# First attention layer: where the next main weights stand on the load queue, and between which weight splits the experts' pieces are prepared

### Which function is being tuned?

```python
def _L0_mix_ref(x, W_qkv, gamma, beta, W_out, b_out):
    qkv = x @ W_qkv                       # (1250,1024) @ (1024,3072)
    q, k, v = (split_heads(t) for t in jnp.split(qkv, 3, axis=-1))   # 16 heads of 64
    attn = jax.nn.relu(jnp.einsum('bhid,bhjd->bhij', q, k) * SCALE)
    out = jnp.einsum('bhij,bhjd->bhid', attn, v)
...
def _L1_ffn_ref(input, Wg, W1, b1, W2, b2):      # W1 (8,1024,256), W2 (8,256,1024)
    h = jax.nn.relu(jnp.einsum('ebsd,edh->ebsh', xm, W1) + b1[:, None, None, :])
    y = jnp.einsum('ebsh,ehd->ebsd', h, W2) + b2[:, None, None, :]
...
x = x + _L0_gnn_ref(xn, edge_index, L0_gnn_W, L0_gnn_b) + _L0_mix_ref(xn[None], ...)[0]
...
x = x + _L1_ffn_ref(_layernorm(x, axis=-1)[None], ...)[0]
```

### What was edited?

The pieces are no longer dealt in near-equal sevenths (9 after each of slots 3, 5, 6, 8, 9 and 11, and 10 after slot 12) but 0 after slot 3, then 8, 10, 7, 11 and 12 after slots 5, 6, 8, 9 and 11, and 16 after slot 12. On the queue, load 3 stands ahead of the loop; in each round the load of the following slot is issued right behind the shuffle and ahead of the round's piece saves and loads, and where a round has two loads, its first stands ahead of the shuffle. The work of each engine stays the same.

```diff
+        PIECE_END = {0: 0, 1: 0, 2: 8, 3: 18, 4: 25, 5: 36, 6: 48, 7: PIECES}
+        AFTER_SLOT = {5: 2, 6: 3, 8: 4, 9: 5, 11: 6}
+
         def pieces_of(p):
-            return range((p - 1) * PIECES // (PAIRS - 1), p * PIECES // (PAIRS - 1))
+            return range(PIECE_END[p - 1], PIECE_END[p])
...
-                for p in range(1, PAIRS):
-                    if n == (3 * p + 4) // 2:
-                        for k in pieces_of(p):
-                            piece(k)
+                if n in AFTER_SLOT:
+                    for k in pieces_of(AFTER_SLOT[n]):
+                        piece(k)
             split(12, 0, 2048)
             for k in pieces_of(PAIRS - 1):
                 piece(k)
...
             shuffle(sp, 0, 0)
+            def load_slot(n):
+                if n < SLOT0["gnn0"]:
+                    load(sp, n, wst[:, 0:2048], A["w_mix0"][n])
+                else:
+                    load(sp, n, wst[:, 0:2048], A["w_gnn0"][n - SLOT0["gnn0"]])
+            load_slot(3)
             for p in range(1, PAIRS):
-                for n in range((3 * p + 3) // 2, (3 * p + 6) // 2):
-                    if n < SLOT0["gnn0"]:
-                        load(sp, n, wst[:, 0:2048], A["w_mix0"][n])
-                    else:
-                        load(sp, n, wst[:, 0:2048], A["w_gnn0"][n - SLOT0["gnn0"]])
+                if p > 1 and (3 * p + 6) // 2 - (3 * p + 3) // 2 == 2:
+                    load_slot((3 * p + 4) // 2)
                 shuffle(sp, p, p % 2)
+                if p < PAIRS - 1:
+                    load_slot((3 * p + 6) // 2)
                 if p == 1:
                     for k in range(2):
                         piece_load(k)
```

### Where does the old version spend its time?

The page is one execution under the profiler, slowest core; times in us unless marked ns, Lnnn a source line. Parts: engine busy times, 40 slices in busy tenths (PEclk is TensorE's granted clock), DMA queues, the critical chain, the costliest instruction groups (busy, mean ns, idle before and its releaser), DMA issues.

```text
span 2562.9 us, 40557 instructions
## 1 busy us (share of the span) xinstructions
PE 2258.7 (88%) x15976; PEld 1527.6 (60%) x15976; DVE 1326.0 (52%) x2378; ACT 735.9 (29%) x1252; POOL 1231.2 (48%) x834
## 2 busy tenths in 40 slices
PE   6995997997999979989688998998999999994998
PEld 5562454454445866666333455775678787884665
DVE  5841561561566859998433346234454553356332
ACT  4241451551565222223100305122112121132332
POOL 6587777777761741110345038601352431731555
PEclk9997998998999989999788999998999999996999
DMA  3323332332351330001200010221101010147786
GB/s 130 85 59 82 92 81 77 90 89 75 91 142 43 114 99 32 18 17 72 114 17 17 1 44 21 64 62 45 50 26 50 25 41 1 55 180 295 139 152 115
DMA packets 99531, 192.20 MB, mean 75 GB/s; under 512 B 22457, under 2 KB 62528, under 8 KB 92966
## 3 DMA queue, kind: packets, MB, share of 16 engines
q1 hardware_dynamic: 82518, 161.00, 19.9%
q0 software_dynamic: 16848, 28.91, 6.8%
HBM read 120.83 MB, written 53.50 MB: 68 GB/s over the span
## 4 chain that ended last, share of the span: by engine, by line
PE 57%; POOL 21%; DVE 10%; issue 7%; DMA 3%; ACT 2%; SPq 0%; DVEq 0%; POOLq 0%; ACTq 0%
PE ps L480 13%; PE ps L482 12%; PE ps L483 12%; POOL edges_sorted L1420 6%; PE ps L837 2%; POOL WR L1365 2%; PE pt L837 2%; POOL WR L1358 2%; POOL WR L1412 2%; POOL WR L1361 2%; POOL WR L1411 2%; POOL WR L1408 2%; DMA WR<-in_w_mix 2%; DVE SR L1680 2%; DVE SR L1792 1%
## 5 line engine op out<-in xcount | busy, mean ns | idle before, releaser
L480 PE MATMUL ps<-WR,RB 128*128 128x256 f16 (+2 forms) x2120 | 599.9, 283 | 31.8 <-DVE SR L1680 24.6
L482 PE MATMUL ps<-WR,RB 128*128 128x256 f16 (+2 forms) x2120 | 599.1, 283 | 0.0
L483 PE MATMUL ps<-WR,RB 128*128 128x256 f16 (+2 forms) x2120 | 598.6, 282 | 0.0
L1358 POOL TENSOR_TENSOR WR<-WR,units 128x2048 f32<-128x2048 f32 (+2 forms) x36 | 148.0, 4111 | 525.7 <-PE ps L480 452.0
L745 DVE SCALAR_TENSOR_TENSOR SR<-ps,SR 128x512 f16<-128x512 f32 (+1 forms) x480 | 274.9, 589 | 85.1 <-ACT SR L710 69.9
L480 PE MATMUL ps<-RB,WR 128*128 128x512 f16 (+1 forms) x720 | 249.5, 347 | 68.9 <-POOL WR L1365 57.9
L710 ACT ACTIVATE SR<-ps 128x512 f16<-128x512 f32 (+1 forms) x480 | 245.9, 519 | 112.4 <-PE ps L664 94.6
L480 PEld LDWEIGHTS ps<-WR,RB 128*128 128x128 f16 x2120 | 209.0, 99 | 77.9 <-issue 16.4
L482 PE MATMUL ps<-RB,WR 128*128 128x512 f16 (+1 forms) x720 | 249.4, 346 | 0.0
L483 PE MATMUL ps<-RB,WR 128*128 128x512 f16 (+1 forms) x720 | 248.8, 346 | 0.0
L483 PEld LDWEIGHTS ps<-WR,RB 128*128 128x128 f16 x2120 | 208.9, 99 | 42.9 <-issue 1.7
(11 more groups left out here) (333 smaller groups left out, 4331.0 us busy)
## 6 DMA issues: line engine op xcount, KB each, us to landing
WR<-in_w_moe SPq DMA_DIRECT2D x64, 256.0 KB, 3.6
moe_split<-WR SPq DMA_DIRECT2D x128, 128.0 KB, 1.8
RB<-moe_split SPq DMA_DIRECT2D x8, 2048.0 KB, 13.1
RB<-RB SPq DMA_DIRECT2D x96, 156.2 KB
WR<-in_w_mix SPq DMA_DIRECT2D x12, 1024.0 KB
WR<-in_w_mix SPq DMA_DIRECT2D x8, 1536.0 KB
RB<-in_x SPq DMA_DIRECT2D x18, 512.0 KB, 6.3
WR<-in_w_out SPq DMA_DIRECT2D x8, 1024.0 KB
```

The source lines that it names most:

```text
L480: m = nc.tensor.matmul(o, ah, bh, start=(k == 0), stop=False)
L482: nc.tensor.matmul(o, ah, bl, start=False, stop=False)
L483: m = nc.tensor.matmul(o, al, bh, start=False, stop=(k == n - 1))
L1358: ch.link(g.tensor_tensor(w, w, units[:, 2:3].to_broadcast([128, width]), ALU.mult))
```

### What were the times without the change?

| | |
|---|---|
| median of 3 runs | 2566.49 us (2564.68 to 2567.38) |
| profiled execution | 2564.67 us, span 2562.9 us, mean granted clock 0.943 |
| PE (TensorE matmul) busy | 2258.7 us, 88% |
| DVE (VectorE) busy | 1326.0 us, 52% |
| POOL (GpSimd) busy | 1231.2 us, 48% |
| ACT (ScalarE) busy | 735.9 us, 29% |
| chain that ended last | PE 57%, POOL 21%, DVE 10%, issue 7%, DMA 3% |

### What happened to the run time?

Faster: a run takes 2.7% less time than it did.

The changed kernel takes 2496.89 us (2496.23 to 2497.26, 4 runs) against 2565.95 us of the kernel before: ratio 0.973, 95% interval 0.9714 to 0.9747, 69.1 us less. The profiled execution has a span of 2495.4 us, 67.5 us shorter.

What follows compares the result with a forecast made beforehand. In the first attention TensorE was to set the pace, 180 us a cycle against GpSimd's 175. Waits of 57.9 us plus 2 us of clock made 60 us saved, less one or two for small new waits: 2508 us, range 2499 to 2524.

Steps and rivals of the forecast that it cites:

- That the waits go, and by which path: First attention layer, slots 4, 7 and 10: TensorE's 57.9 us of waits vanish; split 4 runs from about 165 to 177 us.
- The room at slots 7 and 10: First attention layer: GpSimd's splits 7 and 10 end 13 to 16 us before TensorE wants them.
- The last stretch: End of the first attention: 16 pieces instead of 10, 23 us more, go into GpSimd's idle 57.20 us.
- The clock around the waits: Around the longest wait: about 31 us at the lower clock, 4 us more than the wait; some 2 us come back.
- The deduction for new small waits: One or two us taken off the 60 us saving for small new waits.

### Why the time fell by 69 us, and why the prediction missed by 11

The main cause of the outcome is that TensorE no longer waits for GpSimd's splits of the main weights. Before, it stood still for 27.3, 15.7 and 14.9 us ahead of slots 4, 7 and 10, the projections that follow right behind a value slot; after, at none of them. With the changed order of loads kept and waits of 57.6 us put back at the same slots by another deal of pieces, the kernel took 2561.3 us instead of 2496.9: the gain was gone.

**That the waits go, and by which path: right.** The prediction said that nine pieces and then an exposed weight load of 8.5 us held split 4 back, and that without them it would run from 165 to 177 us. It ran from 165.8 to 177.2 us. It said that with the loads hidden GpSimd would have each split ready in time, and it had. The halves of the change show both needs. With the new order of loads alone the kernel took 2525.3 us, with 20.5 us of waits left, nearly all at slot 4, where the pieces still stood. With the new deal alone it took 2525.1 us, with 22.4 us left at slots 7 and 10, where loads of 8 to 10 us were still exposed behind pieces.

**The room at slots 7 and 10: right in kind, too large.** Predicted were 13 to 16 us between the end of the split and TensorE's demand; measured were 11.1 and 9.0 us. Both cycles behind it were off. TensorE was to need 180 us for three slots and took 178.2 and 176.5: the 180 was the distance of two splits less the wait, and so still held the slow matmuls behind the wait, the cost that the next step missed. GpSimd was to need 175 us, from its counts of splits, scatters and pieces; its splits came 181.5 and 178.6 us apart, the first since 48 scatters with the gaps between them took 77 us instead of 71, the second with 1.7 us of waiting for TensorE. So it lost some of the lead of 14.4 us that it had at slot 4.

**The last stretch: right.** The prediction put six more pieces of the experts' weights into GpSimd's idle time of 57.2 us behind its last split. They went there, and 36.4 us of it were left.

**The clock around the waits: the step that failed.** TensorE's granted clock fell to its lower level in a wait and came back only some way into the work behind it. The prediction took 2 us for all of it, from one stretch of 60 us whose mean granted clock was 0.74: 31 us at the lower level (1.2 of 2.4 GHz), the wait of 27.3 us taken off, half of the rest. Two things were wrong in that. The lower level doesn't begin with the wait: the granted clock was still 1.00 from 192 to 194 us, with TensorE idle since 191.8, so more of the low stretch lies behind the wait: 5.8 us of work, from 219.1 to 224.9 us, where the prediction had 4. And there were three waits, not one. The first tile behind each, from the first matmul to the copy of the finished tile, took 8.24, 7.58 and 7.91 us against 5.39 without a wait: 7.6 us in all, where the sum had 2. The Trainium skill, in "TensorE: Matmul & The Clock Gate", Part 1, says that back-to-back matmuls of 512 columns start 426.7 ns apart at 1.2 GHz and 215.7 ns at 2.4 GHz; the trace agrees, with 0.43 us apart before 225 us and 0.215 us behind it.

**The deduction for new small waits: not needed.** One or two us were taken off; no wait for a split came in their place.

The time that the profile shows, from the start to the first normalization behind the attention (the end of the stage that was changed), in us saved. An eviction is the copy of a slot's first finished tile.

| from | to | saved | of it the wait | of it the slow first tile |
|---|---|---|---|---|
| start | slot 4, first eviction | 30.3 | 27.3 | 2.9 |
| there | slot 7, first eviction | 17.1 | 15.7 | 2.2 |
| there | slot 10, first eviction | 17.7 | 14.9 | 2.5 |
| there | first normalization | -0.2 | 0 | 0 |
| | | 64.9 | 57.9 | 7.6 |

The 0.8 us missing in the second row lie between slots 4 and 5: from first eviction to first eviction the changed kernel takes 76.8 us there, with a momentary fall of the granted clock (0.91 over 260 to 280 us), and the kernel before 75.8. So the stage gave 64.9 us instead of the 58.5 forecast, 6.4 us more: 5.6 of slow tiles that the sum lacked and 1.5 of the deduction that wasn't needed, less 0.7 for such falls and roundings.

**Behind the stage: not foreseen, and luck in part.** The span shrank by another 2.6 us net, in parts that the change doesn't touch. In one, between two normalizations of the second half, the kernel before takes 23.7 us, with a granted clock of 0.85 and 0.92 around them, and the changed one 21.2 us, at 1.00:

```profile
1399.46 1.32 POOL L424 TENSOR_TENSOR negm<-mv,units 128x1 f32<-128x1 f32 x1 [7.76 <-DVE mv L418]
1423.18 0.19 POOL L424 TENSOR_TENSOR negm<-mv,units 128x1 f32<-128x1 f32 x1 [12.06 <-DVE mv L418]
```

```profile
1335.06 1.32 POOL L424 TENSOR_TENSOR negm<-mv,units 128x1 f32<-128x1 f32 x1 [7.67 <-DVE mv L418]
1356.29 0.19 POOL L424 TENSOR_TENSOR negm<-mv,units 128x1 f32<-128x1 f32 x1 [10.44 <-DVE mv L418]
```

(The first pair is of the kernel before, the second of the changed one.) The same stretch took 23.7 us in four of the other variants and 21.2 us in two, in no order with how long TensorE had waited in the attention: 23.7 us in one where it had hardly waited, 21.2 us in one with 22.4 us of waits. Another 1.6 us come in because the medians are 69.1 us apart and the profiled spans 67.5. With 6.4 and 2.6 us that makes 10.6 of the 11.1 us between 2508 and 2496.9; the last half us is the kernel before, which the forecast had at 2566.5 and this comparison at 2565.95. No term of the prediction stood for the time behind the stage, and there the work was the same and the time was not.

**The short falls of the clock.** They come where TensorE pauses, most at the end of an attention. In the changed kernel the clock fell at 266.2 and 621.2 us; ahead of the first fall TensorE was busy for half of the time, but so it was at 441 to 444 us, where nothing fell (table by stretch: length, busy of PE, PEld, DVE, ACT, POOL, PEclk, DMA, GB/s):

```profile
263.00:266.00 3.00, 1.49 (x12) 0.72 (x10) 1.70 (x6) 1.08 (x3) 2.44 (x3) 1.00 0.45 104
441.00:444.00 3.00, 1.66 (x14) 0.79 (x11) 1.70 (x6) 1.08 (x3) 2.53 (x3) 1.00 0.33 98
...
266.00:270.00 4.00, 3.82 (x28) 2.14 (x29) 0.12 (x1) 0.70 (x1) 3.84 (x4) 0.57 0.50 145
```

Why one such end brings a fall and the next doesn't stays open.

**How much of the 7.6 us is truly the change's.** Filling three waits of 57.6 us with matmuls, to hold the clock up, brought two of the three first tiles from 7.69 and 7.18 to 5.39 us, and yet the first normalization moved by only 0.3 us: short falls of the clock came elsewhere in the stage, about 1.5 us each (the whole kernel became 3.9 us faster, but behind the attention). Waits of 57.6 us put back moved the first normalization by 60.8, not 63.7. So a wait cost about its length and 1 us net in that comparison, against 2.3 us in the two kernels of the change. That the slow tiles are gone is shown; that the clock they cost stays won is shown for this pair of kernels and not as a rule.

### What carries over to other kernels?

A helper engine that feeds the main one on time should get its side work by the length of the interval to the next demand, not in equal shares, and whatever it needs next must stand ahead of the side work on the queue: each alone gave 41 us here, both 69. For a wait of the main engine, count its length, and look at the spacing of the matmuls right behind it; one mean clock over a wide stretch hides what belongs to the idle time and what to work. When the waits go, check whether the room left holds: here it shrank from 14.4 to 11.1 and 9.0 us from one cycle to the next, as the helper's cycle was the longer one.

### What did the runs show of the hardware?

- In the kernel before, TensorE's granted clock stayed at 1.00 for some 2.4 us after the engine fell idle ahead of slot 4, then went to half, and stayed there for 5.8 us of work behind the wait (14 matmuls 0.43 us apart). A wait of 2.1 us (new order of loads, old deal of pieces, slot 10) had a first matmul of 0.39 us and not 0.61, but right behind it the clock fell all the same, to a mean of 0.65 from 569 to 572 us.
- The granted clock also falls for a moment behind much shorter pauses of TensorE (1.5 us of idle time from 263 to 266 us in the changed kernel, the longest single pause 0.9 us): slices of 20 us with 0.91, one between 60 and 755 us in the kernel before (beside those at the waits), two in the changed one, none with three waits put back, five with those waits filled by matmuls. A fall cost 1.6 us between two slots that are otherwise 75.2 us apart.
